# Four layers of transformer blocks on eight cores: router logits from raw rows, splits moved between engines, small loads dealt out

### What does this kernel compute?

```python
x = L0_attn_x                                             # (32, 256, 128)
x = x + 0.5 * L0_ffn(layernorm(x))                        # stage a: expert choice
x = x + L0_attn(layernorm(x))                             # stage b
x = x + 0.5 * L0_ffn(layernorm(x))                        # stage c: expert choice, same weights
x = x + 0.5 * L1_ffn(layernorm(x))                        # stage d: token choice, top 2 of 8 and a shared expert
x = x + L1_attn(layernorm(x))                             # stages ec, em: attention, projection, MLP
x = x + 0.5 * L1_ffn(layernorm(x))                        # stage f: token choice, same weights as d
return x

def layernorm(x): return (x - mean(x)) / sqrt(var(x) + 1e-5)

def L0_ffn(x):                                            # 8 experts, capacity 65 of 256 tokens
    scores = softmax(x @ router_w.T)                      # (b, s, 8)
    gate_vals, sel_idx = top_k(scores.swapaxes(1, 2), 65) # each expert chooses its tokens
    h = gelu(tokens(x, sel_idx) @ w1[e] + b1[e])          # 128 -> 512
    y = (h @ w2[e] + b2[e]) * gate_vals                   # 512 -> 128
    return zeros_like(x).at[sel_idx].add(y)
```

### What does the change do?

It has three parts. In `token_choice`, the 20 small loads are no longer issued after round 1 in one go but four at a time, behind the gates of rounds 2 to 6. In both expert-choice stages, TensorE turns raw x instead of the normalised one; the router is centred once (each column less its mean, by a product with 1/128 and a subtraction), and VectorE scales the logits by `rstd` ahead of the softmax; GpSimd, not VectorE, makes `xn` and `xn_lo`, which only the gather reads now. In stage a, the splits are dealt out anew: GpSimd splits experts 0 to 2 alone ahead of the loop, experts 3 to 7 are rounded by ScalarE and their rest taken by VectorE in steps 0 to 4 of the loop; `store_slots` moves into step 0.

```diff
 token_choice, SyncE
                 widen_gates(r)
                 if first_time and r == 1:
                     load_stack(sp, S, 3)
-                    for dst, src, done in loads:
-                        sp.dma_start(dst, src).then_inc(done, 16)
+
+                for dst, src, done in loads[4 * (r - 2):4 * (r - 1)] if r >= 2 else ():
+                    sp.dma_start(dst, src).then_inc(done, 16)
 expert_choice, GpSimd
             for u in range(UNITS):
                 layernorm_rstd(pool, T, tmp, s_var, s_rstd, slice(u * UT, (u + 1) * UT), u)
-            for e in (*ahead["routing"], *ahead["choosing"]):
-                if e not in late_split:
-                    split_rest(pool, ahead["buffers"], e)
+            pool.wait_ge(s_rstd, UNITS)
+            for u in range(UNITS):
+                for t in range(u * UT, (u + 1) * UT):
+                    ins = pool.tensor_scalar(xn[:, t, :], x[:, t, :], mean[:, t:t + 1], rstd[:, t:t + 1], ALU.subtract, ALU.mult)
+                ins.then_inc(s_xn, 1)
+            for u in range(UNITS):
+                pool.wait_ge(s_xhi, u + 1)
+
+                pool.wait_ge(s_round, 1)
+                ts = slice(u * UT, (u + 1) * UT)
+                pool.tensor_tensor(T["xn_lo"][:, ts, :], xn[:, ts, :], T["xn_hi"][:, ts, :].bitcast(F32), ALU.subtract).then_inc(s_xlo, 1)
+            for e in early_split:
+                split_rounded(pool, ahead["buffers"], e)
+                split_rest(pool, ahead["buffers"], e)
...
                 spread_tokens(pool, e, range(BATCH // 2, BATCH), s_spread[1])
-                if e < len(late_split):
-                    split_rest(pool, ahead["buffers"], late_split[e])
 expert_choice, VectorE
-            for u in range(UNITS):
-                dve.wait_ge(s_rstd, u + 1)
-                for t in range(u * UT, (u + 1) * UT):
-                    ins = dve.tensor_scalar(xn[:, t, :], x[:, t, :], mean[:, t:t + 1], rstd[:, t:t + 1], ALU.subtract, ALU.mult)
-                ins.then_inc(s_xn, 1)
-            for u in range(UNITS):
-                dve.wait_ge(s_xhi, u + 1)
-                ts = slice(u * UT, (u + 1) * UT)
-                dve.tensor_tensor(T["xn_lo"][:, ts, :], xn[:, ts, :], T["xn_hi"][:, ts, :].bitcast(F32), ALU.subtract).then_inc(s_xlo, 1)
+                if start and u == 0:
+                    dve.wait_ge(s_mean, 1)
+                    dve.tensor_tensor(W["centred"][:, :], W["router"][:, :], ps_cnt[:, 0, 0, 0:E], ALU.subtract).then_inc(s_centred, 1)
...
+            dve.wait_ge(s_rstd, UNITS)
             dve.wait_ge(s_lg, UNITS)
-            chain(dve.tensor_reduce(red[:, 0, :], ps_l[:, :, :], AX.X, ALU.max))
-            dve.tensor_tensor(score[:, :, :], ps_l[:, :, :], bcast(red[:, 0, :], E), ALU.subtract).then_inc(s_in, 1)
+            chain(dve.tensor_tensor(score[...], ps_l[...], by_chunk, ALU.mult))      # by_chunk: rstd, spread
+            chain(dve.tensor_reduce(red[:, 0, :], score[:, :, :], AX.X, ALU.max))
+            dve.tensor_tensor(score[:, :, :], score[:, :, :], bcast(red[:, 0, :], E), ALU.subtract).then_inc(s_in, 1)
...
                 if step < E:
                     rest_of_h(step)
+                if step == 0:
+                    store_slots()
+                if step < len(late_split):
+                    dve.wait_ge(ahead["buffers"]["s_wl"], late_split[step])
+                    split_rest(dve, ahead["buffers"], late_split[step])
 expert_choice, TensorE
             def turn_x(u):
-                pe.wait_ge(s_xn, u + 1)
+                if start:
+                    pe.wait_ge(start["x"][u], 16)
                 for k in range(UT):
-                    ins = pe.transpose(ps_x[:, u, k * P:(k + 1) * P], xn[:, u * UT + k, :], ident[:, :])
+                    ins = pe.transpose(ps_x[:, u, k * P:(k + 1) * P], x[:, u * UT + k, :], ident[:, :])
...
             constants_loaded(pe)
+            if start:
+                pe.wait_ge(start["mean"], 1)
+                pe.matmul(ps_cnt[:, 0, 0, 0:E], tmp_mean[:, :].to_broadcast([P, P]), W["router"][:, :], start=True, stop=True).then_inc(s_mean, 1)
 expert_choice, ScalarE
             act.activation(chosen[:, 0, 0:1], ident[:, 0:1], ACT.Exp)
-            for e in ahead["routing"]:
-                split_rounded(act, ahead["buffers"], e)
             for u in range(UNITS):
                 act.wait_ge(s_xt, u + 1)
                 act.activation(xT[:, u, :], ps_x[:, u, :], ACT.Copy).then_inc(s_xT, 1)
+            act.wait_ge(s_in, 1)
+            act.activation(score[:, :, :], score[:, :, :], ACT.Exp).then_inc(s_out, 1)
             for u in range(UNITS):
+                act.wait_ge(s_xn, u + 1)
                 ts = slice(u * UT, (u + 1) * UT)
                 act.activation(T["xn_hi"][:, ts, :], xn[:, ts, :], ACT.Copy).then_inc(s_xhi, 1)
-            act.wait_ge(s_in, 1)
-            act.activation(score[:, :, :], score[:, :, :], ACT.Exp).then_inc(s_out, 1)
...
-            for e in ahead["choosing"]:
-                if e not in late_split:
-                    split_rounded(act, ahead["buffers"], e)
...
                 if step < len(late_split):
-                    split_rounded(act, ahead["buffers"], late_split[step])
+
+                    act.wait_ge(ahead["buffers"]["s_wl"], late_split[0])
+                    split_rounded(act, ahead["buffers"], late_split[step], by_act=True)
```

More of the change, by code:

```diff
@@ L212, in top2_gates, with weight_buffers @@
     dve.tensor_tensor(gate, key[:, :, :], lg[:, :, :], ALU.mult).then_inc(s_gates, 1)
-def weight_buffers(n, raw, split, by_act, lent):
+def weight_buffers(n, raw, split, lent):
     return {"raw": lent + [n.sb(f"raw{b}", [P, 2, F]) for b in range(len(lent), raw)],
             "wh": [n.sb(f"wh{b}", [P, 2, F], F32R) for b in range(split)],
-            "wl": [n.sb(f"wl{b}", [P, 2, F], F32R) for b in range(split)], "by_act": by_act,
+            "wl": [n.sb(f"wl{b}", [P, 2, F], F32R) for b in range(split)],
             "s_raw": [n.sem(f"weights_in{b}") for b in range(raw)], "s_wh": n.sem("weights_hi"), "s_wl": n.sem("weights_lo")}
@@ L236, in load_expert, with split_rounded @@
     sp.dma_start(raw[:, 1, :].rearrange("p (c d) -> p c d", c=FC), weights[e][1]).then_inc(done, 16)
-def split_rounded(eng, B, e):
+def split_rounded(eng, B, e, by_act=False):
     raw, wh = buffer(B, "raw", e), buffer(B, "wh", e)
     eng.wait_ge(buffer(B, "s_raw", e), 32 * (e // len(B["raw"]) + 1))
-    if e < B["by_act"]:
+    if by_act:
         eng.activation(wh[:, :, :], raw[:, :, :], ACT.Copy).then_inc(B["s_wh"], 1)
@@ L1213, in expert_choice @@
     UPTO, ALL, AFTER = range(3)
-    late_split = [e for e in ahead["choosing"] if e in ahead["gathering"]]
+    early_split, late_split = (ahead[k] for k in ("early", "late"))
     NW = BATCH * CAP
@@ L1223, in expert_choice @@
         red = n.sb("red", [P, 2, TILES])
+        tmp_mean = n.sb("one_by_d", [P, 1])
         score, slots, gates, chosen, tied = (n.sb(k, [P, TILES, E]) for k in ("score", "slots", "gates", "chosen", "tied"))
@@ L1250, in expert_choice @@
         s_xhi, s_xlo, s_c, s_in, s_out, s_p, s_rows = (n.sem(k) for k in ("xn_hi", "xn_lo", "chain", "shifted", "exp_done", "probs", "rows_turned"))
+        s_mean, s_centred = n.sem("router_mean"), n.sem("router_centred")
         s_round, s_thr, s_mask, s_cnt, s_place = (n.sem(k) for k in ("rounds", "threshold_turned", "masks", "counted", "slots_ready"))
@@ L1297, in _ @@
                     sp.dma_start(dst, src).then_inc(done, 16)
-            for e in ahead["routing"]:
+            for e in early_split[:2]:
                 load_expert(sp, ahead["buffers"], ahead["weights"], e)
@@ L1301, in _ @@
                 sp.dma_start(dst, src).then_inc(done, 16)
-            for e in ahead["choosing"]:
+            for e in (*early_split[2:], *late_split):
                 load_expert(sp, ahead["buffers"], ahead["weights"], e)
@@ L1312, in _ @@
             if start:
+                pool.memset(tmp_mean[:, :], 1.0 / D).then_inc(start["mean"], 1)
                 pool.wait_ge(start["neg_half"], 1)
@@ L1337, in _ @@
                 layernorm_stats(dve, T, st, tmp, s_stats, s_var, slice(u * UT, (u + 1) * UT), u)
-            for u in range(UNITS):
-                dve.wait_ge(s_rstd, u + 1)
-                for t in range(u * UT, (u + 1) * UT):
-                    ins = dve.tensor_scalar(xn[:, t, :], x[:, t, :], mean[:, t:t + 1], rstd[:, t:t + 1], ALU.subtract, ALU.mult)
-                ins.then_inc(s_xn, 1)
-            for u in range(UNITS):
-                dve.wait_ge(s_xhi, u + 1)
-                ts = slice(u * UT, (u + 1) * UT)
-                dve.tensor_tensor(T["xn_lo"][:, ts, :], xn[:, ts, :], T["xn_hi"][:, ts, :].bitcast(F32), ALU.subtract).then_inc(s_xlo, 1)
+                if start and u == 0:
+                    dve.wait_ge(s_mean, 1)
+                    dve.tensor_tensor(W["centred"][:, :], W["router"][:, :], ps_cnt[:, 0, 0, 0:E], ALU.subtract).then_inc(s_centred, 1)
             chain = Chain(dve, s_c)
```

(30 more changed lines are left out.)

### What does the profiler show before the change?

The page is one execution under the profiler, slowest core; times in us unless marked ns, Lnnn a source line. Parts: engine busy times, 40 slices in busy tenths (PEclk is TensorE's granted clock), DMA queues, the critical chain, the costliest instruction groups (busy, mean ns, idle before and its releaser), DMA issues. The chain is left out here.

```text
span 668.5 us, 9932 instructions; the slowest of 8 cores (663.1 to 668.5 us)
## 1 busy us (share of the span) xinstructions
PE 555.9 (83%) x3510; PEld 459.0 (69%) x3510; DVE 485.3 (73%) x1142; ACT 375.1 (56%) x561; POOL 134.0 (20%) x131
## 2 busy tenths in 40 slices
PE   3178987899943799899589997899997759999996
PEld 2177965777723799677378875688885557788885
DVE  4749867777746488669399977767773876888885
ACT  3345713767642376387368862566654226777774
POOL 4627636010020056100330005000001511000000
PEclk9986978999985789799889998999999688999999
DMA  7702000101000000133633000101000000301111
GB/s 179 202 1 64 1 0 18 28 21 33 18 1 0 1 1 1 32 85 100 146 95 95 32 1 0 32 19 30 19 17 1 0 1 0 97 33 63 33 31 33
DMA packets 27943, 26.18 MB, mean 39 GB/s; under 512 B 4095, under 2 KB 21139, under 8 KB 27894
## 3 DMA queue, kind: packets, MB, share of 16 engines
q1 hardware_dynamic: 27894, 25.54, 14.3%
HBM read 21.27 MB, written 0.59 MB: 33 GB/s over the span
## 5 line engine op out<-in xcount | busy, mean ns | idle before, releaser
L647 DVE CUSTOM_DVE_ANT_0 ec_sums<-ec_ps_s,k_within 128x256 f32<-128x256 f32 x128 | 48.2, 421 | 21.9 <-PE ec_ps_s L777 21.8
L641 DVE TENSOR_REDUCE b_mx<-b_ps_s 128x2 f32<-128x512 f32 x64 | 43.2, 687 | 18.7 <-PE b_ps_s L777 18.6
L938 ACT ACTIVATE ec_pT<-ec_ps_t 128x512 f32<-128x512 f32 x64 | 38.1, 598 | 29.1 <-PE ec_ps_t L799 28.0
L938 ACT ACTIVATE b_pT<-b_ps_t 128x512 f32<-128x512 f32 x64 | 37.9, 597 | 21.2 <-PE b_ps_t L790 20.4
L432 ACT ACTIVATE f_h<-f_ps_h 128x1024 f32<-128x1024 f32 x36 | 36.6, 1027 | 16.4 <-PE f_ps_h L261 16.2
L442 ACT ACTIVATE d_hh<-d_h 128x1024 fp32r<-128x1024 f32 x36 | 37.5, 1058 | 12.0 <-DVE d_h L487 11.8
L432 ACT ACTIVATE d_h<-d_ps_h 128x1024 f32<-128x1024 f32 x36 | 36.5, 1026 | 12.2 <-PE d_ps_h L261 12.0
L442 ACT ACTIVATE f_hh<-f_h 128x1024 fp32r<-128x1024 f32 x36 | 38.0, 1062 | 6.7 <-DVE f_h L487 6.4
L259 PE MATMUL d_ps_y<-d_hh,k_stack_hi 128*128 128x512 f32 x72 | 29.7, 413 | 11.9 <-DVE d_hl L496 11.9
L496 DVE TENSOR_TENSOR f_hl<-f_h,f_hh 128x1024 fp32r<-128x1024 f32 x32 | 38.7, 1222 | 0.2
L790 PE MATMUL b_ps_t<-b_qm,b_kz 128*128 128x256 f32 x128 | 36.0, 317 | 3.4 <-DVE b_qm L655 2.0
(11 more groups left out here) (507 smaller groups left out, 1751.3 us busy)
## 6 DMA issues: line engine op xcount, KB each, us to landing
k_rawstack<-in_L_ffn_w SPq DMA_DIRECT2D x12, 256.0 KB, 6.0
k_rawstack<-in_L_ffn_routed_up SPq DMA_DIRECT2D x8, 256.0 KB, 3.6
k_rawstack<-in_L_ffn_routed_down SPq DMA_DIRECT2D x8, 256.0 KB, 4.6
d_gates_wide<-gate_rows SPq DMA_DIRECT2D x8, 256.0 KB, 4.0
d_xT<-gate_rows SPq DMA_DIRECT2D x8, 256.0 KB, 4.8
f_gates_wide<-gate_rows SPq DMA_DIRECT2D x8, 256.0 KB, 3.9
f_xT<-gate_rows SPq DMA_DIRECT2D x8, 256.0 KB, 3.6
b_kz<-b_ks SPq DMA_DIRECT2D x28, 64.0 KB, 2.0
```

Of the source, the lines that this page charges most:

```text
L641: ins = dve.tensor_reduce(mx[:, u, :], ps_s[:, head % 2, :, :], AX.X, ALU.max)
L647: ins = dve.tensor_tensor_reduce(sums[:, head % 2, c, :], ps_s[:, head % 2, c, :], dist["within"][:, c, :], 1.0, LOWEST, ALU.add, ALU.max, ...
L938: act.activation(pT[:, head % (QUADS * HG), :, :], ps_t[:, head % 2, :, :], ACT.Exp, scale=SM_SCALE).then_inc(sem["probs"], 1)
```

### What were the times without the change?

| | before |
|---|---|
| measured time, median of 3 | 672.99 us (672.27 to 673.75) |
| the profiled execution's own time | 670.34 us |
| its span on the slowest core | 668.5 us |
| busy: PE, DVE, ACT, POOL | 83%, 73%, 56%, 20% |
| stage a: eight turns of x; sixteen router products | 2.21 us; 3.58 us (from 13.66 us) |
| stage a: first gather on PE; first product of the expert loop | 35.91 us; 43.03 us |
| stage a, split of one expert's weights: ScalarE rounding; GpSimd rest | 1.06 us; 2.35 us |
| stage d: SyncE issues the 20 small loads | 297.17 to 321.87 us |
| stage d: gates of round 2 issued | 323.32 us |
| GpSimd normalising two 128x128 tiles in stage ec | 1.58 us |

### What happened to the run time?

The kernel now needs 3.6% less time.

The kernel takes 649.3 us, the one before 672.6 us: a ratio of 0.9639 (0.9607 to 0.9672). That is 23.3 us less by the medians, and 24.3 by the ratio, which leaves a disturbed run of the changed kernel out.

The account below looks back on a forecast made before the run. The prediction took TensorE to bound most of the kernel, but to be waiting where the change acts. Its terms, 11.5 + 4.5 + 3.1 - 1.0 = 18.1 us off 673.0, gave 655 us, with 80% between 650 and 661.

Parts of the forecast that it names:

- I give back 1.0 us: Stage a's expert loop: VectorE takes five more rests of weights, which fit with little slack; a loss of 1.0 us.
- beside a GpSimd that splits: Stage a's loop: VectorE was busy 34.9 of 38.5 us beside GpSimd's splits; without splits, 33.4 us was to fit.
- The small loads: Stage d: twenty loads in a row delay round 2's gates; dealt out four at a time they hide, 11.5 us gained.
- The router from raw rows in stage c: Stage c: the turn starts with the statistics, at 195.8 instead of 200.6 us; less extra scaling, 4.5 us gained.
- The router from raw rows in stage a: Stage a: logits come near 13.9 instead of 17.3 us; less 0.3 us for scaling, 3.1 us gained.
- its sentence on a slower end: Late GpSimd blocks VectorE in the choice, late splits starve the loop: over 20 us, 676 us; 3% chance of slower.
- GpSimd's preparation of layer 1 would still finish in time: Stage d: the preparation waits for the last small load but still has rounds 7 and 8 to finish in.

### Why was the prediction wrong: the size of the gain?

The direction was right and most of the mechanism too; the gain was 18.1 us in the forecast and 23.3 us by the measured medians (649.3 us instead of 655, with 650 as the low end; ratio 0.9639, 0.9607 to 0.9672). Over half of the measured gain, 13.0 us in the mean of the cores, came from stage d, where two of the small loads no longer held up the gates of round 2, for which VectorE waited. With the twenty small loads put back in one go in the changed kernel, stage d took 130.8 us again and the kernel 661.3 us; with nothing changed in the kernel before but two of those loads moved behind the gates of round 6, it took 659.1 us. The remaining 11 us are the earlier choice of tokens in stages a and c (2.2 and 4.7 us) and the shorter expert loop of stage a (4.1 us).

**The step that failed: "I give back 1.0 us" in the expert loop of stage a.** It gained 4.1 us (52.1 to 48.0 us), 5.1 us off the forecast, and this is most of the gap. The forecast added five rests of weights to VectorE's busy time, found that they fit, and charged a little for tightness. That compared busy times and did not ask what the loop before waited for. TensorE stood still there for 2.9 to 4.0 us on every core, for VectorE's first rest of h (what rounding leaves of the output of GELU). This operation of 1.23 us took 5.01 us beside GpSimd's rests of weights, and it had been queued behind the storing of the slots. The change undid both. In the kernel before, the order of the slots alone shortened the loop by 4.0 us, the two rests moved to VectorE alone by 4.7 us, and both by 5.3 us. The wait needed both causes, so the gains don't add. The gains go beyond the wait, 3.3 us in the mean, because TensorE's granted clock fell to 0.50 early in the loop and came back later where TensorE had waited: its mean over the loop was 0.86 before and 0.92 in the changed kernel. From the time worked at the lower level, this is worth 1.4 to 1.8 us, an estimate. The three further rests that VectorE takes in the changed kernel leave 4.1 of the 5.3 us; that they cost the difference of 1.2 us is inferred. With all five rests given back to GpSimd in the changed kernel, the loop took 59.5 us and the kernel 661.7 us. The forecast's own words, "beside a GpSimd that splits", named the collision, but it was used only to say that VectorE had room.

**The small loads: the size nearly right, 11.5 us forecast and 13.0 us measured, the reason for the wait not.** The term was the longest wait of VectorE for gates, 11.2 us on one core. On the eight cores the waits for gates summed to 13.3 to 18.1 us each, and to 1.9 to 4.7 us in the changed kernel. TensorE, which waits for VectorE behind them, stood for 11.1 us less in the mean of the cores. So the forecast sized the wait well; what it left out is the clock, whose mean in stage d rose from 0.93 to 0.98. That the clock makes up the other 2 us is inferred. The reason given, twenty issues in a row, was not the real one. Two of the twenty, the loads into 83 partitions, made the next issue take 10.7 us, and in that time the 16 DMA engines were busy for a share of 0.06. Dealing the loads out worked because it put these two behind the gates of round 5, where they still held SyncE for 8.7 us. With these two moved and 18 still in a row, stage d took 116.8 us; with the two merely cut into 80 and 3 partitions, 118.9 us and the kernel 659.9 us. The Trainium skill, page DMA: Bandwidth & Descriptors, section on why a DMA increments its semaphore by 16, says that a transfer is spread over the largest number of engines, at most 16, that divides its outermost dimensions; by that rule 83 partitions get one and 80 get 16. The traces agree: the share of 0.06 is one engine of sixteen, and with the cut it was 0.87 between 302 and 308 us.

**The router from raw rows in stage c: right, 4.5 us forecast and 4.7 us measured.** The turn started with the statistics, and the scaling by rstd cost one small operation of 0.23 us.

**The router from raw rows in stage a: the mechanism right, the size off, 3.1 us forecast and 2.2 us measured.** The nine rounds started 3.2 us earlier in the mean of the cores, as forecast. From the choice to the last one-hot matrix, though, VectorE needed 10.4 us instead of 9.3, while GpSimd was splitting weights beside it. Two products of 64 columns took 1.02 and 2.26 us in the changed kernel, the eight one-hot matrices 6.53. With GpSimd held back until those matrices were made, they took 0.23, 0.22 and 4.97 us, the whole stretch 6.0 us, the loop started at 35.25 us instead of 39.8 and the kernel took 645.2 us. So most of this collision is older than the change, which added 1.1 us to it. The prediction had named it in its sentence on a slower end and had not put it in the sum.

**GpSimd's preparation of layer 1 would still finish in time: right.** It ran to 374.6 us on the slowest core, where stage d ended at 382.7 us.

**Stage b was 1.0 us shorter** in the profiled executions, and no edit touches it. It took 98.0 to 100.2 us in the eight kernels of the experiments, 99.0 before and 97.9 after, so most of this is what the stage moves by itself.

### What carries over to other kernels?

Before work is moved between VectorE and GpSimd, look for operations of one shape whose longest time is several times their median, and see what the other engine did meanwhile; the sum of busy times hides it, and the cost falls where another engine waits. When a wait needs two causes, each fix alone gets most of the gain (4.0 and 4.7 of 5.3 us here), so measure them apart and together before adding them up. When the queue of loads is late, look for the issue that is long and then at the load ahead of it: a partition count such as 83 can be cut into 80 and 3, which gave 12.1 us of stage d, where moving the two loads gave 14.2. Where a wait of TensorE is to go, look at the granted clock around it as well: with the waits gone, its mean rose from 0.86 to 0.92 in the loop and from 0.93 to 0.98 in stage d.

### What did the runs show of the hardware?

- VectorE's operations were held for as long as GpSimd's ran. A product of two SBUF tiles of 64 columns took 2.26 us beside a GpSimd operation of 2.34 us and 0.22 us without it; two spreads took 8.30 us beside GpSimd's spreads and rests of weights and 1.01 us otherwise. Between the held ones, the same kind of operation with one operand in PSUM took its usual 0.21 us, and so did MAX8 with 0.42 us in the nine rounds. The Trainium skill, page SBUF — State Buffer, section Who interferes with whom, says that a VectorE instruction with two SBUF inputs contends with a GpSimd instruction that reads SBUF, that `tensor_scalar` can contend too, and that the loser waits for the whole instruction; the trace agrees with the 2.26 beside 2.34 us. The measurement also goes beyond one instruction: the first rest of h, 1.23 us elsewhere, started at 50.42 us and ended at 55.43, 1.1 us after GpSimd had ended two spreads and a rest of weights (50.17 to 54.33 us).
- It holds in the other direction as well. At the start of its preparation of layer 1, GpSimd's cast of one column took 0.19 us and its product of 16 columns 0.28 us in the kernel before, where VectorE was busy for 0.8 of 12 us (320 to 332 us). The same two took 1.06 and 2.19 us in the changed kernel, where VectorE was busy for 37.3 of 40 us (335 to 375 us). The cast ended at 355.35 us, just as the first of VectorE's two products beside it did (354.08 to 356.64 us, both).
- A load of 332 KB into 83 partitions and one of 83 KB behind it held back the next issue of SyncE for 10.7 us in one kernel and 8.7 us in another, whatever that issue was (0.5 KB or 256 KB), and cutting them at partition 80 brought it down to 0.97 us. While the issue was held, the 16 DMA engines were busy for a share of 0.06 in the first and 0.07 in the second kernel, at 27 and 28 GB/s; with the cut the share was 0.87.
- TensorE's granted clock fell to 0.50 in the expert loop of stage a while TensorE was busy, and came back later where TensorE had waited in between: on core 4 of the kernel before it was 0.50 from 48 to 60 us, around a wait of 2.9 us, and on core 0 of the changed kernel, without a wait, it was 0.50 from 46 to 48 us and 1.00 from 50 us.
